# A power ahead of the last send, and residual and logits in one matmul

### What does this kernel compute?

```python
x = layernorm(x + attention(x, w_q, w_k, w_v, w_o))
logits = x @ Wg + bg
idx = argmax(softmax(logits))
h = gelu(x @ W1[e] + b1[e])
y = h @ W2[e] + b2[e]
x = layernorm(x + y[e = idx])
```

### What does the change do?

Each group's power is issued on GpSimd after the third send of the group in front, and ahead of its fourth; the power of the second dense block stands ahead of the very last send. The residual of a block and its logits come from four matmuls against one operand, which holds the identity and the centred gate weights side by side (136 columns), two tiles to a bank; VectorE copies them out in four pieces instead of two. Lines that only change by blanks are left out.

```diff
--- before.py
+++ after.py
@@ -66,7 +66,8 @@
         ids = sb("ids", [P, TILES], I32)
         rank = sb("rank", [P, E], F32)
         wg_raw = sb("wg_raw", [P, E], F32)
-        wg_centred = sb("wg_centred", [P, E], F32)
+        back_and_gates = sb("back_and_gates", [P, C + E], F32)
         bg_sb = sb("bg_sb", [P, E], F32)
         stats = sb("stats", [P, NT, 6], F32)
         aggr = sb("aggr", [P, NT, 2], F32)
@@ -185,7 +186,7 @@
         j_bank = bank[7]
 
 
-        logits_at = t_bank[1][:, 0:NT * E].rearrange("p (t e) -> p t e", e=E)
+        residual_at = [t[:, 0:2 * (C + E)].rearrange("p (t c) -> p t c", c=C + E) for t in t_bank]
         counts_at = t_bank[1][:, 0:(NT + 1) * E]
         place_at = t_bank[1][:, 0:NT * E].rearrange("p (t e) -> p t e", e=E)
         total_at = t_bank[1][:, NT * E:(NT + 1) * E]
@@ -272,8 +273,6 @@
         centred_psum = sem("centred_psum")
         centred = sem("centred")
         r_copied = sem("r_copied")
-        logits_psum = sem("logits_psum")
-        logits_copied = sem("logits_copied")
         stats_ready = sem("stats_ready")
         aggr_ready = sem("aggr_ready")
         moments_ready = sem("moments_ready")
@@ -413,6 +412,7 @@
             pool.affine_select(out=pick_raw[:, :, :], in_=pick_raw[:, :, :], compare_op=ALU.not_equal, fill=1.0,
                                base=0, pattern=[[-1, E], [0, P]], channel_multiplier=1).then_inc(small_ready, 1)
             pool.wait_ge(consts_ready, 2)
+            pool.tensor_copy(back_and_gates[:, 0:C], ident[:, :])
             pool.tensor_copy(ident_r[:, :], ident[:, :]).then_inc(small_ready, 1)
             pool.wait_ge(small_ready, 2)
             pool.tensor_copy(pick[:, :, :].rearrange("k e p -> k (e p)"),
@@ -496,8 +496,8 @@
                 pool.tensor_tensor(rstd2[:, tiles], var2[:, tiles], minus_half[:, 0:count], ALU.pow
                                    ).then_inc(rstd2_ready, 1)
 
-            def send_out(n):
-                for k in group_tiles(n):
+            def send_out(n, some):
+                for k in group_tiles(n)[some]:
                     pool.wait_ge(out_ready, k + 1)
                     pool.indirect_dma_start(out, bass.IndirectOffsetOnAxis(xs[:, k, C:ROW].bitcast(U32), 0),
                                             out_sb[:, k, :], None, bounds_check=SORTED * P - 1, oob_is_err=False
@@ -508,13 +508,18 @@
                 pool.tensor_tensor(rstd_last[:, last, :], var_last[:, last, :], minus_half[:, :], ALU.pow
                                    ).then_inc(rstd_last_ready, 1)
 
             invert_deviation(B - 1)
+            second_rstd(0)
             for n in range(GROUPS):
-                if n == 5:
+                send_out(n, slice(0, NT - 1))
+                if n == 4:
                     last_rstd(0)
-                second_rstd(n)
-                send_out(n)
-            last_rstd(1)
+                if n + 1 < GROUPS:
+                    second_rstd(n + 1)
+                else:
+                    last_rstd(1)
+                send_out(n, slice(NT - 1, NT))
 
         @block.tensor
         def _(pe):
@@ -571,13 +576,11 @@
                 pe.matmul(out_bank[:, :], ident_r[:, :], xT_hi[:, d, :], start=False, stop=True).then_inc(y_psum, 1)
 
             def transpose_out():
                 for i in range(NT):
-                    t = slice(i * P, (i + 1) * P)
-                    last = pe.transpose(t_bank[0][:, t], rT[:, t], ident[:, :])
+                    last = pe.matmul(residual_at[i // 2][:, i % 2, :], rT[:, i * P:(i + 1) * P], back_and_gates[:, :],
+                                     start=True, stop=True)
                 last.then_inc(yt_psum, 1)
-                for i in range(NT):
-                    last = pe.matmul(logits_at[:, i, :], rT[:, i * P:(i + 1) * P], wg_centred[:, :], start=True, stop=True)
-                last.then_inc(logits_psum, 1)
 
             def centre_gates():
                 pe.wait_ge(centre_ready, 1)
@@ -610,10 +613,10 @@
                 pe.wait_ge(normed, 8 * g + 1)
                 d = (g + 1) // PAIRS - 1
                 if d >= 0 and p == 1:
-                    pe.wait_ge(r_copied, d + 1)
+                    pe.wait_ge(r_copied, 2 * d + 1)
                 transposes(0, p % 2, [(0, 3, j) for j in range(4)])
                 if d >= 0 and p == 1:
-                    pe.wait_ge(logits_copied, d + 1)
+                    pe.wait_ge(r_copied, 2 * d + 2)
                 if d >= 0 and p == 5 and d not in DENSE:
                     pe.wait_ge(place_step, 4 * d + 3)
                 if g == 3:
@@ -783,8 +786,7 @@
                 if e == 0:
                     pe.wait_ge(chosenT_ready, 2 * last + 2)
                 if j == 0:
-                    pe.wait_ge(r_copied, B)
-                    pe.wait_ge(logits_copied, B)
+                    pe.wait_ge(r_copied, 2 * B)
                 if j >= 2:
                     pe.wait_ge(masked, j - 1)
                 if j == 6:
@@ -876,7 +878,7 @@
             def copy_y(from_bank, count):
                 act.wait_ge(y_psum, count)
                 if not (count == 1):
-                    act.wait_ge(logits_psum, count - 1)
+                    act.wait_ge(yt_psum, count - 1)
                 act.activation(rT[:, :], from_bank[:, :], ACT.Copy).then_inc(y_copied, 1)
 
             def step(b, p, before, after):
@@ -1031,19 +1033,17 @@
 
             def copy_r(d):
                 dve.wait_ge(yt_psum, d + 1)
-                tiles = t_bank[0][:, :].rearrange("p (t c) -> p t c", c=C)
-                if d in DENSE:
-                    dve.tensor_copy(x1_last[:, DENSE.index(d), :, :], tiles).then_inc(r_copied, 1)
-                else:
-                    if d > 0:
-                        dve.wait_ge(rows_sent, 16 * NT * d)
-                    dve.tensor_copy(x1[:, :, 0:C], tiles).then_inc(r_copied, 1)
-                dve.wait_ge(logits_psum, d + 1)
-                dve.tensor_copy(raw_logits[:, :, :], logits_at).then_inc(logits_copied, 1)
+                rows = x1_last[:, DENSE.index(d), :, :] if d in DENSE else x1
+                if d not in DENSE and d > 0:
+                    dve.wait_ge(rows_sent, 16 * NT * d)
+                for n in range(2):
+                    two = slice(2 * n, 2 * n + 2)
+                    dve.tensor_copy(rows[:, two, 0:C], residual_at[n][:, :, 0:C])
+                    dve.tensor_copy(raw_logits[:, two, :], residual_at[n][:, :, C:C + E]).then_inc(r_copied, 1)
 
             def first_stats(d):
                 rows = x1_last[:, DENSE.index(d), :, :] if d in DENSE else x1
-                dve.wait_ge(r_copied, d + 1)
+                dve.wait_ge(r_copied, 2 * d + 2)
                 for i in range(NT):
                     last = dve.bn_stats(stats[:, i, :], rows[:, i, 0:C])
                 last.then_inc(stats_ready, 1)
@@ -1181,7 +1181,7 @@
                     subtract(k_lo[:, 1 - par, :], j_bank[:, :], k_hi[:, 1 - par, :], k_rounded, g + 2, k_split)
                 if g == 3:
                     dve.wait_ge(centred_psum, 1)
-                    dve.tensor_copy(wg_centred[:, :], t_bank[1][:, 0:E]).then_inc(centred, 1)
+                    dve.tensor_copy(back_and_gates[:, C:C + E], t_bank[1][:, 0:E]).then_inc(centred, 1)
                 if b > 0:
                     if p == 1:
                         first_stats(b - 1)
```

### What does the profiler show before the change?

How to read it: one execution, slowest core, us unless ns; L and a number is a source line. 1 busy time by engine, 2 the same in 40 slices (tenths; PEclk the granted TensorE clock), 3 DMA queues, 4 the chain that set the end, 5 groups by cost and what they waited for, 6 DMA issues and landing times.

```text
span 760.9 us, 15402 instructions
## 1 busy us (share of the span) xinstructions
PE 731.0 (96%) x5121; PEld 513.5 (67%) x5121; DVE 558.1 (73%) x1972; ACT 534.8 (70%) x1549; POOL 377.3 (50%) x682
## 2 busy tenths in 40 slices
PE   5799999999999999999999999999999999999993
PEld 3566677666766676667666676667666676667772
DVE  4677758877688758875787758875888868856684
ACT  5688867888588858886688858886788758855440
POOL 5477624546254624554354634553455524432675
PEclk9899999999999999999999999999999999999997
DMA  9994000000000000000000000000000153113310
GB/s 309 340 340 140 2 1 1 2 2 15 1 1 1 14 3 1 3 8 8 2 1 1 16 1 1 2 8 8 2 1 4 52 150 82 28 62 85 111 50 24
DMA packets 22654, 35.78 MB, mean 47 GB/s; under 512 B 2457, under 2 KB 13729, under 8 KB 22576
## 3 DMA queue, kind: packets, MB, share of 16 engines
q1 hardware_dynamic: 20816, 31.64, 13.5%
q0 software_dynamic: 1760, 3.17, 1.3%
HBM read 13.94 MB, written 21.31 MB: 46 GB/s over the span
## 4 chain that ended last, share of the span: by engine, by line
PE 88%; POOL 4%; DVE 3%; issue 2%; ACT 1%; DMA 0%; POOLq 0%; SPq 0%; DVEq 0%
PE bank L545 21%; PE bank L552 20%; PE bank L560 19%; PE bank L522 10%; PE bank L523 8%; PE bank L524 8%; POOL out L502 3%; DVE out_sb L1257 1%; PE bank L579 1%; POOL rstd L496 1%; PE bank L576 1%; ACT probs L854 1%; DMA xT<-in_xT 0%; DVE bank L1002 0%; POOL rstd_last L508 0%
## 5 line engine op out<-in xcount | busy, mean ns | idle before, releaser
L438 POOL TENSOR_SCALAR probs<-probs,rsums 128x512 f32<-128x512 f32 (+3 forms) x512 | 265.5, 536 | 335.5 <-DVE rsums L1008 328.0
L1002 DVE CUSTOM_DVE_ANT_0 bank<-bank,mask 128x512 f32<-128x512 f32 (+3 forms) x512 | 246.3, 502 | 82.8 <-PE bank L545 82.6
L854 ACT ACTIVATE probs<-bank,negmax 128x512 f32<-128x512 f32 (+3 forms) x512 | 267.5, 531 | 29.4 <-DVE negmax L1002 29.2
L552 PE MATMUL bank<-ident,probs 128*128 128x128 f32 x1280 | 175.6, 276 | 1.7 <-POOL probs L438 1.0
L1016 DVE COPY pT<-bank 128x512 f32<-128x512 f32 (+1 forms) x192 | 123.4, 643 | 73.1 <-PE bank L552 73.1
L552 PEld LDWEIGHTS bank<-ident,probs 128*128 128x128 f32 x1280 | 146.3, 141 | 35.8 <-DVE pT L1016 14.5
L560 PE MATMUL bank<-pT,v_sb 128*64 128x512 f32 (+3 forms) x1024 | 152.0, 439 | 0.1
L560 PEld LDWEIGHTS bank<-pT,v_sb 128*64 128x64 f32 x1024 | 68.0, 136 | 77.6 <-issue 59.3
L860 ACT ACTIVATE pT<-bank 128x512 f32<-128x512 f32 (+2 forms) x192 | 94.1, 490 | 34.0 <-PE bank L552 30.4
L545 PE MATMUL bank<-k_hi,q_lo 64*128 64x512 f32 (+3 forms) x512 | 102.9, 399 | 4.3 <-ACT probs L854 4.3
L854 ACT ACTIVATION_READ_ACCUMULATOR probs<-bank,negmax 128x1 f32 x512 | 106.8, 209 | 0.0
(11 more groups left out here) (168 smaller groups left out, 977.7 us busy)
## 6 DMA issues: line engine op xcount, KB each, us to landing
sorted_rows<-fill SPq DMA_DIRECT2D x1, 16770.0 KB, 56.5
w_tile<-in_experts SPq DMA_DIRECT2D x31, 192.5 KB, 2.5
xs<-sorted_rows SPq DMA_DIRECT2D x31, 64.5 KB, 1.9
xT<-in_xT SPq DMA_DIRECT2D x1, 1792.0 KB, 10.5
w_all<-in_experts SPq DMA_DIRECT2D x1, 1540.0 KB, 7.0
wv_raw<-in_wvT SPq DMA_DIRECT2D x1, 512.0 KB, 4.6
wo_raw<-in_wo SPq DMA_DIRECT2D x1, 512.0 KB, 11.4
out<-out_last SPq DMA_DIRECT2D x2, 256.0 KB, 2.3
```

The lines of the kernel that those rows point to most:

```text
L438: pool.tensor_scalar(rows, rows, rsums[:, par, i, h:h + 1], 1.0, ALU.mult, ALU.mult).then_inc(normed, 1)
L552: last = pe.transpose(t_bank[t_no][:, n * P:(n + 1) * P], probs[:, par, h, at:at + P], ident[:, :])
L854: act.activation(probs[:, par, h, rows_of(i)], s_bank[slot][h][:, 0:w], ACT.Exp, scale=-1.0, bias=negmax[:, par, i, h:h + 1], accum_out=su ...
L1002: dve.tensor_tensor_reduce(out=s, in0=s, in1=mask[:, S - w:S], scale=-1.0, scalar=-MASKED, op0=ALU.add, op1=ALU.min, accum_out=negmax[:, p ...
```

### How fast was the old version?

| what | before |
|---|---|
| median of three runs | 761.85 us |
| profiled execution, its span | 762.96 us, 760.9 us |
| TensorE busy | 731.0 us (96%) |
| VectorE, ScalarE, GpSimd busy | 558.1, 534.8, 377.3 us |
| granted TensorE clock, mean | 0.987 |
| chain that ended last, by engine | PE 88%, POOL 4%, DVE 3%, issue 2% |
| L502 (send) on that chain | 3% |
| starts of the eight powers of the sorted groups | 696.11, 704.86, 712.39, 719.84, 726.95, 735.10, 742.22, 749.34 us |
| starts of the two powers of the dense blocks | 734.07, 755.03 us |

### Did it help?

Run time went down by 0.65%.

| what | before | changed |
|---|---|---|
| median, same chip | 762.17 us (4 runs, 761.37 to 764.06) | 757.46 us (4 runs, 756.93 to 758.06) |
| ratio, 95% interval | | 0.9935 [0.9915, 0.9955] |
| span of the profiled execution | 760.9 us | 756.3 us |
| chain that ended last, by engine | PE 88%, POOL 4%, DVE 3% | PE 91%, DVE 4%, POOL 1% |

The changed kernel is faster by 4.7 us. The forecast was 752.8 us (750 to 757): the side is right, and the gain is about half of the 9 us that were forecast.

What follows compares the result with a forecast made beforehand. TensorE was taken to bound attention, and GpSimd the sorted tail until TensorE takes over there. Attention's 2.4 us and the tail's 6.7 us came off: 761.85 - 2.4 - 6.7 = 752.8 us, range 750 to 757.

Steps and rivals of the forecast that it cites:

- this mechanism: Sorted tail: the held-back send fills GpSimd's 1.19 us idle, its round falling from 7.11 to 5.9 or 6.2 us.
- The tail: Sorted rounds: GpSimd's round shrinks, TensorE takes over at 6.45 us, last power starts near 742 to 743: 6.5 to 7 us less.
- the last send would stand behind the last dense power: End of the kernel: the last send now stands behind that power, but lands no later than the store.
- the store set the end: End of the kernel keeps its form: moments of the last dense block, power, scaling, store.
- Attention: Residual transposes and logits on TensorE: 0.3 to 0.45 us less a block, eight blocks, 2 to 3 us.
- the delay of VectorE's masks would be hidden: Attention: VectorE's next masks slip by about 0.3 us, hidden by the 2.4 us of weighing values behind them.
- The eighth block: End of attention: one of the eight blocks, counted at the same 0.3 to 0.45 us saving.
- The other side: Later fourfold copy delays TensorE 0.6 us in seven blocks, powers waiting for variance stall GpSimd: 764 us; slower 0.03.

### Why the gain came, and why it was half of the forecast

**Main cause of the gain.** Before, GpSimd set the pace of the rounds over sorted rows: a power, 1.19 us of waiting for the first scaled rows, four sends, 7.1 us in all. Holding one send back and issuing it behind the next power fills that wait. With this order alone the kernel took 0.9941 [0.9920, 0.9962] of the time of the kernel before beside it, 4.5 us less; the whole change took 0.9935 [0.9915, 0.9955], 4.7 us less. From the first send to the last sorted power the traces show 49.42 us before and 44.60 us after. The forecast had the side, the place and this mechanism right.

**The tail was expected to give 6.7 us; this is the term that was mis-sized.** The step was that GpSimd falls to 6.2 us a round, TensorE takes over at 6.45 us, and both keep to that up to a last sorted power at 742 to 743 us, 6.3 to 7.3 us earlier than before. From the first send to that power it came only 4.8 us earlier, at 744.43. The undisturbed rounds do fall to 6.16 and 6.18 us. TensorE's 6.45 us a round never held a power up, as none but the first waited for its variance, but TensorE had little to spare: it was busy for 43.79 of the 44.60 us, against 46.30 of 49.42 before. What the step left out is VectorE's order of work in two rounds. Ahead of the scaling of the fifth group it has two masks of the second dense block (it multiplies an expert's hidden rows by a mask of the tokens that chose this expert). Their GELU output goes over the buffer that TensorE is still reading for the first dense block. VectorE stood 1.97 us, the power's result lay 2 us unused, and GpSimd waited 1.88 us for scaled rows. Before, GpSimd was late enough to hide most of this: VectorE's wait at this place was 0.49 us. With a buffer of its own for the first two experts' hidden rows, the stretch from the first send to the last power fell from 44.60 to 42.75 us, and the kernel took 755.92 us, 0.9899 [0.9880, 0.9917] of the kernel before. Those 42.75 us are what the step had come to (49.42 less 6.3 to 7.3 is 42.1 to 43.1). In the next round GpSimd waited another 1.17 us. By the trace the first dense block's moments and scaling come on top of VectorE's usual round there; no run takes them away, and 0.82 us of the wait stayed with the new buffer. A third round, of 6.74 us, had a power of 1.61 instead of 1.05 us; why is open.

**That the last send would stand behind the last dense power was a misreading**, of the forecast and of the description of the change alike. The last group has three tiles, so all its three sends still stand ahead of that power, and the end after the last sorted power did not shrink: 11.56 us before, 11.87 us after. It cost nothing by itself. With that power truly ahead of the last send it started 1.32 us earlier, and the time from the first send to the end was 56.44 us instead of 56.47. The forecast also had the store set the end. In every trace the span ends 4.8 us after GpSimd's last power or send, and in both of these kernels the drain of GpSimd's queue ends after SyncE has the store behind it, by 2.0 us (755.5 and 753.5) and by 0.9 us (756.1 and 755.2). The Trainium skill, page "Perfetto Trace Analysis", section "DMA Instruction — SWDGE (GPSIMD)", says that the profile's end of such a send is the end of writing its descriptors and not of moving the data. The trace of the kernel with the last power ahead agrees: its last send is shown up to 750.93 us, and SyncE's wait for the rows ended at 752.1.

**Attention was expected to give 2.4 us; it gave 1.7 us, and 0.55 us of it was lost at once.** The step was that four matmuls with identity and gates side by side save 0.3 to 0.45 us in each of eight blocks. Each block's matmuls (eight instructions in the trace) save 0.26 us (1.36 to 1.10 us up to the next scores), and the seven blocks that end inside attention bring it from 576.71 to 575.02 us. That the delay of VectorE's masks would be hidden held: the period of a block fell by 0.25 us too, 83.46 to 83.21 us. The eighth block was counted like the others, and that failed: behind it there is no weighing of values to hide VectorE's copy. From the last residual to the first send the time grew from 9.09 to 9.64 us, as the copy waits for the whole eight matmuls instead of four transposes and is cut in four. When the first half was copied while TensorE worked on the second, it fell to 9.22 us, so the wait is 0.42 of the 0.55 us.

**The start.** In the profile the changed kernel reached its first residual 1.05 us later. In its first 31 us the granted clock was 0.83 on average against 0.89. Later executions with the same start and attention reached it at 114.29 and 114.53 with 0.89, and at 115.07 and 115.11 with 0.83. So some 0.7 us of the 1.05 us in this pair of profiles go with the clock. What made it differ is open: three of the five profiles with the combined matmuls have the lower value and neither of the two without, too few to tell whether the change has a part in it. The other 0.35 us are open too. All five parts: +1.05 - 1.69 + 0.55 - 4.82 + 0.31 = -4.60 us, the difference of the two spans.

**The other side** that the forecast named, VectorE holding up TensorE in each block and powers waiting for their variance, did not come: with the combined matmuls alone, GpSimd's order as before, the kernel took 0.9970 [0.9958, 0.9982] of the time of the kernel before, and in the changed kernel no sorted power but the first waited for its variance.

### What carries over to other kernels?

When one engine's idle wait is filled, work forward with every engine that serves it in order, and with the odd rounds by themselves: here two rounds out of eight, in which extra work and a buffer still being read stood ahead of the needed result, held 3 us of waiting, 2.45 us more than the usual gaps of 0.30 us. A shorter program on one engine is worth its full gain only where something hides the later hand-over; at the end of a stage count the whole chain behind it. Before reordering the last two instructions of an engine, look whether one of them or the sum of both sets the end.

### What did the runs show of the hardware that was not expected?

- The span ends 4.77 to 4.83 us after GpSimd's last power or send in all seven traces, also where the store's scaling had ended at the same moment as that send. There the drain of its queue ends 0.2 us before the span (748.4 plus 7.13 us, of 755.7).
- The granted clock fell from 1.00 to 0.50 for about 3.4 us during the sorted rounds of three executions. TensorE had been busy for all of the 2 us before in one (with the new order of sends alone) and for 1.58 us of them in another (the kernel before). In the third (the combined matmuls alone) it had stood for 2.86 us and worked for 0.4 us, and the sixteen matmuls from 746.30 on took 3.46 us. In the first the sixteen matmuls took 3.68 us instead of 2.05, and the last power came 1.6 us later. In the kernel before they took 3.43 us at 730.90, and the next powers still came 7.12 us apart: in that execution the same fall cost the powers nothing.
- VectorE's four scalings took 1.29 us where a send started some 0.15 us after them (717.49 and 717.65 in the changed kernel) and 1.11 us where none ran beside them, and such a send 1.10 instead of 0.97 us. Where the send started first (732.49, the scaling at 732.56), they took 1.06 and 1.11 us. The Trainium skill, page "SBUF — State Buffer", section "SBUF: two separate sides", has GpSimd and those VectorE operations that use the shared pair of ports under an exclusive lock, for which the second of the two waits until the other's instruction is through. The delays here, 0.13 to 0.18 us, are shorter than one of the four scalings (some 0.28 us); whether the lock is in them, no run takes apart.
